# A fourth place for FFN weights, a PSUM column for the attention maxima, and the elu's lower branch moved on ScalarE

**Profiler page.** The page is one execution under the profiler, slowest core; times in us unless marked ns, Lnnn a source line. Parts: engine busy times, 40 slices in busy tenths (PEclk is TensorE's granted clock), DMA queues, the critical chain, the costliest instruction groups (busy, mean ns, idle before and its releaser), DMA issues.

```text
span 2348.3 us, 22315 instructions
## 1 busy us (share of the span) xinstructions
PE 1758.3 (75%) x9126; PEld 793.6 (34%) x9126; DVE 819.7 (35%) x1386; ACT 510.6 (22%) x757; POOL 331.8 (14%) x263
## 2 busy tenths in 40 slices
PE   5995677778999997676677786666676676677776
PEld 4663334445656543222222231222222222222232
DVE  6998999995323421101011111101001111122222
ACT  1222778786422021100011110100000010010010
POOL 1112677775340000000000000000000000000000
PEclk8997878889999998897899998888888989988987
DMA  5000211111050215999999999999999999999997
GB/s 165 1 1 18 73 60 60 47 54 47 33 133 0 108 54 208 425 425 425 425 425 425 425 411 425 425 424 425 426 417 425 425 389 425 425 420 425 425 425 294
DMA packets 125189, 649.66 MB, mean 277 GB/s; under 512 B 9832, under 2 KB 12916, under 8 KB 125087
## 3 DMA queue, kind: packets, MB, share of 16 engines
q1 hardware_dynamic: 123431, 645.87, 67.7%
q10 hardware_dynamic: 1656, 2.37, 0.4%
HBM read 640.37 MB, written 3.98 MB: 274 GB/s over the span
## 4 chain that ended last, share of the span: by engine, by line
DMA 46%; PE 29%; DVE 5%; ACT 4%; issue 3%; SPq 1%; POOL 1%; DVEq 0%; ACTq 0%
DMA arena<-in_L_ffn_w_dram 45%; PE ps L1847 6%; PE ps L1608 6%; PE ps L1813 5%; PE ps L1570 3%; PE ps L1657 2%; PE ps L1519 2%; ACT ps L702 1%; DVE arena L1108 1%; PE ps L1720 1%; DMA arena<-row_dram 1%; DVE ps L1067 1%; SPq L515 1%; ACT arena L693 1%; PE ps L1685 1%
## 5 line engine op out<-in xcount | busy, mean ns | idle before, releaser
L1813 PE MATMUL ps<-arena 128*32 128x512 f32 x2304 | 329.2, 714 | 220.9 <-DMA arena<-in_L_ffn_w_dram 214.3
L1847 PE MATMUL ps<-arena 128*32 128x384 f32 x3072 | 341.7, 597 | 161.0 <-DMA arena<-in_L_ffn_w_dram 160.8
L1519 PE MATMUL ps<-arena 125*97 125x313 f32 x640 | 231.4, 507 | 53.0 <-DVE arena L1108 47.1
L1847 PEld LDWEIGHTS ps<-arena 128*32 128x32 f32 x3072 | 104.7, 127 | 379.2 <-DMA arena<-in_L_ffn_w_dram 207.4
L574 POOL TENSOR_TENSOR arena<-arena 125x626 f32<-125x626 f32 x160 | 221.2, 1405 | 67.5 <-ACT arena L693 49.3
L1334 DVE SCALAR_TENSOR_TENSOR arena<-ps,arena 125x384 f32<-125x384 f32 x160 | 98.9, 618 | 368.2 <-PE ps L1720 365.9
L1813 PEld LDWEIGHTS ps<-arena 128*32 128x32 f32 x2304 | 75.2, 124 | 430.9 <-DMA arena<-in_L_ffn_w_dram 244.8
L1275 DVE RECIPROCAL arena<-ps 128x1 f32<-128x1 f32 x8 | 1.3, 168 | 510.4 <-PE ps L1685 510.4
L616 POOL COPY arena<-arena 128x384 f32<-128x384 f32 x14 | 6.7, 506 | 1177.3 <-PE ps L1813 860.3
L1519 PEld LDWEIGHTS ps<-arena 125*97 125x97 f32 x640 | 113.2, 191 | 156.5 <-DVE arena L1108 67.3
L702 ACT ACTIVATE ps<-arena 125x626 f32<-125x626 f32 x160 | 124.4, 778 | 73.7 <-DVE arena L1108 54.6
(11 more groups left out here) (239 smaller groups left out, 1629.6 us busy)
## 6 DMA issues: line engine op xcount, KB each, us to landing
arena<-in_L_ffn_w_dram SPq DMA_DIRECT2D x384, 1536.0 KB, 15.7
arena<-in_x_dram SPq DMA_DIRECT2D x2, 3360.0 KB
arena<-al_dram SPq DMA_DIRECT2D x16, 313.0 KB, 3.8
arena<-row_dram SPq DMA_DIRECT2D x16, 312.5 KB, 3.7
arena<-row_dram SPq DMA_DIRECT2D x16, 273.4 KB, 4.2
out_dram<-arena SPq DMA_DIRECT2D x5, 672.0 KB
arena<-in_L_ffn_phi_dram SPq DMA_DIRECT2D x1, 3072.0 KB, 28.1
arena<-in_L_gnn_W_dram ACTq DMA_DIRECT2D x6, 384.0 KB, 10.9
```

The source lines that it names most:

```text
L1519: last = m.matmul(OUTB[:, f, :], H1[:, k, b % HEADS, :], PR[u % 3][:, HS2 * f:HS2 * f + HS2], start=(k == 0), stop=(k == NT - 1))
L1813: last = m.matmul(ps[32 * q:32 * q + 32, j, :], XGS[:, k, q, PSLOT * b:PSLOT * b + 32], RG[slot][:, q, 512 * j:512 * j + 512], start=(u == ...
L1847: last = m.matmul(ps[32 * q:32 * q + 32, 3 + f, 0:HALF], HTS[:, 2 * k + j, q, PSLOT * b:PSLOT * b + 32], RG[slot][:, q, D * j + HALF * f:D ...
```

**Timings so far.**

- time, median of 3: 2348.13 us
- the profiled execution: time, span in its trace: 2350.17 us, 2348.3 us
- busy, share of the span: PE 75%, DVE 35%, ACT 22%, POOL 14%
- chain that ended last, by engine: DMA 46%, PE 29%, DVE 5%, ACT 4%, issue 3%
- largest line of that chain: DMA of the expert weights, 45%
- weight DMAs: 384 issues of 1536.0 KB, two to a fetch, 15.7 us to landing (median)
- 300 to 588 us, inside the 16 blocks: PE 227.55, DVE 247.15, ACT 222.19, POOL 196.58 us busy of 288

**Computes.**

```python
def gat_layer(x, W, a_src, a_dst, bias, src, dst, heads, out_c, concat):
    h = (x @ W).reshape(n, heads, out_c)
    al_s = jnp.einsum('nhc,hc->nh', h, a_src)
    al_d = jnp.einsum('nhc,hc->nh', h, a_dst)
    e = jax.nn.leaky_relu(al_s[src] + al_d[dst], 0.2)
    m = segment_max(e, dst)
    ex = jnp.exp(e - m[dst])
    z = segment_sum(ex, dst)
    alpha = ex / (z[dst] + 1e-16)
    out = segment_sum(h[src] * alpha[:, :, None], dst)
    ...
# gnn: out = gat(elu(gat(layernorm(x), heads=8, out_c=96)), heads=1, out_c=768);  x = x + out

# soft mixture of 64 experts with 16 slots each; m = 1250 nodes, d = 768, hidden 1536
logits = jnp.einsum('bmd,npd->bmnp', x, phi_n)
D = softmax(logits, axis=1)                       # over the nodes
C = softmax(logits.reshape(bsz, m, n * p), -1)    # over the 1024 slots
Xs = jnp.einsum('bmd,bmnp->bnpd', x, D)
hdn = layernorm(Xs) @ w1 + b1                     # w1: (64, 768, 1536) f32
Ys = gelu(hdn) @ w2 + b2                          # w2: (64, 1536, 768) f32
Y = jnp.einsum('bsd,bms->bmd', Ys, C);  x = x + Y
```

**Patch.** Fetch 3 gets a place of its own, used once: three quarters of it lie in the memory that the late half of the logits takes later (the logits are laid out by halves for this), one in memory of the first half of `phi`. It waits for the transposed `phi` and, for its last quarter, for the last early product of logits, no longer for a use of the ring. Later fetches go round the ring one place earlier. The column of maxima moves from SBUF to PSUM; of the three small operations behind it one becomes a `tensor_scalar` and one reads the PSUM column in place of an SBUF one. The lower branch (`below`) is issued after unit 8 in place of unit 5. Two semaphores become one, and the late maximum over slots is taken in two steps.

```diff
-        MCOL = at(SM + 448, HT, parts=NP)
+        MCOL = ps[0:NP, 1, 136:136 + HT]
...
-        L = at(L_OFF, NT, SLOTS, parts=NP)
+        L = at(L_OFF, 2, NT, 512, parts=NP)
...
+        XW = [at(RG_OFF - HID * (3 - q), HID) for q in range(3)] + [at(PHT_OFF + HID, HID)]
...
+        def turn_of(n):
+            return n if n < ONCE else n - 1
...
             def fetch(n):
-                k, b, slot = u // SUB, u % SUB, n % RING
+                k, b, slot = u // SUB, u % SUB, turn_of(n) % RING
+                if n == ONCE:
+                    for q in range(QUAD):
+                        if q == 0:
+                            sp.wait_ge(phT_psum, ST)
+                        if q == QUAD - 1:
+                            sp.wait_ge(l_psum, NT)
+                        sp.dma_start(XW[q], w1[g * GE + SUB * q + b, 128 * k:128 * k + 128, :]).then_inc(once_in, 16)
+                    return
                 if n == 0:
                     sp.wait_ge(o2_psum, NT)
-                elif n >= RING:
-                    sp.wait_ge(w_used, n - RING + 1)
+                elif n > ONCE:
+                    sp.wait_ge(w_used, n - RING if n < ONCE + 1 + RING else n - RING + 1)
...
-                    if k == 5 and b >= 2:
+                    if k == NT - 2 and b >= 2:
                         below(b - 2)
...
                 c.step(v.tensor_reduce(MCOL, PST(0, HT, 0)[0:NP], AX_X, ALU.max))
                 c.step(v.scalar_tensor_tensor(out=TCOL, in0=MCOL, scalar=1.0, in1=al, op0=ALU.mult, op1=ALU.add))
-                c.step(v.scalar_tensor_tensor(out=XCOL, in0=TCOL, scalar=SLOPE, in1=TCOL, op0=ALU.mult, op1=ALU.max))
-                return v.scalar_tensor_tensor(out=COLS[:, 0, :], in0=al, scalar=SLOPE, in1=XCOL, op0=ALU.mult, op1=ALU.subtract)
+                c.step(v.tensor_scalar(XCOL, TCOL, 0.0, SLOPE - 1, ALU.max, ALU.mult))
+                return v.scalar_tensor_tensor(out=COLS[:, 0, :], in0=MCOL, scalar=-SLOPE, in1=XCOL, op0=ALU.mult, op1=ALU.add)
...
             def slot_max(i):
-                c.step(v.tensor_reduce(RM[:, i:i + 1], L[:, i, :], AX_X, ALU.max))
+                c.step(v.tensor_reduce(RMH, L[:, :, i, :], AX_X, ALU.max))
+                c.step(v.tensor_reduce(RM[:, i:i + 1], RMH, AX_X, ALU.max))
```

More of the change, by code:

```diff
@@ L79 @@
 NPB = 3
+ONCE = RING
 class Chain:
@@ L253, in gnn_ffn @@
         PH = [at(PHT_OFF + KD * 512 * r, KD, 512) for r in range(2)]
+        XW = [at(RG_OFF - HID * (3 - q), HID) for q in range(3)] + [at(PHT_OFF + HID, HID)]
+        assert RG_OFF - 3 * HID >= L_OFF + 512 * NT
         XG = [at(PHT_OFF + D * r, KD, 128) for r in XSLOT]
@@ L285, in gnn_ffn @@
         CMN = at(SM + 730, FG)
+        RMH = at(SM + 734, 2, parts=NP)
         RSH = at(SM + 736, NT, 2, parts=NP)
@@ L329, in pairs, with group @@
             return v.rearrange("p (c n j) -> p c j n", j=2, n=128)[:, k // 2, k % 2, :]
+        def group(s):
+            return L[:, s // FG, :, 128 * (s % FG):128 * (s % FG) + 128]
+        def turn_of(n):
+            return n if n < ONCE else n - 1
         def sums_by(p):
@@ L368, in gnn_ffn @@
         b2row_in = sem("b2row_in"); phi_in = sem("phi_in"); par_in = sem("par_in");
-        ident_ready = sem("ident_ready"); iota_ready = sem("iota_ready"); cnt_zero = sem("cnt_zero")
+        ident_ready = sem("ident_ready"); cnt_zero = sem("cnt_zero")
         dve_c = sem("dve_c"); count_c = sem("count_c"); attend_c = sem("attend_c"); pool_c = sem("pool_c")
         span_ready = sem("span_ready"); span_all = sem("span_all"); windows_ready = sem("windows_ready")
-        edge_cast = sem("edge_cast"); edgeT_psum = sem("edgeT_psum"); av_psum = sem("av_psum"); mask_ready = sem("mask_ready"); a1_ready = sem("a1_ready");
+        edge_cast = sem("edge_cast"); edgeT_psum = sem("edgeT_psum"); av_psum = sem("av_psum"); a1_ready = sem("a1_ready");
         wT_psum = sem("wT_psum"); wT_ready = sem("wT_ready"); wa_psum = sem("wa_psum"); wa_ready = sem("wa_ready"); wa2_ready = sem("wa2_ready"); nb_ready = sem("nb_ready"); h1_ones = sem("h1_ones")
@@ L399, in gnn_ffn @@
         w_in = [sem(f"w_in{s}") for s in range(RING)]
-        w_used = sem("w_used"); xgs_zero = sem("xgs_zero"); xgs0_ready = sem("xgs0_ready"); xgs_ready = sem("xgs_ready"); hs_ready = sem("hs_ready")
+        once_in = sem("once_in"); w_used = sem("w_used"); xgs_zero = sem("xgs_zero"); xgs0_ready = sem("xgs0_ready"); xgs_ready = sem("xgs_ready"); hs_ready = sem("hs_ready")
         hT_psum = sem("hT_psum"); hb_ready = sem("hb_ready"); h_ready = sem("h_ready"); ys_ready = sem("ys_ready")
@@ L538, in _ @@
             c.step(g.affine_select(out=MASK, in_=MASK, compare_op=ALU.is_ge, fill=0.0, base=0, pattern=[[128, KD], [-HC, HEADS]], channel_multiplier=1))
-            g.affine_select(out=MASK, in_=MASK, compare_op=ALU.is_ge, fill=0.0, base=HC - 1, pattern=[[-128, KD], [HC, HEADS]], channel_multiplier=-1).then_inc(mask_ready, 1)
-            g.iota(IOI, pattern=[[1, NT * WIN]], base=1, channel_multiplier=0).then_inc(iota_ready, 1)
+            g.affine_select(out=MASK, in_=MASK, compare_op=ALU.is_ge, fill=0.0, base=HC - 1, pattern=[[-128, KD], [HC, HEADS]], channel_multiplier=-1).then_inc(ident_ready, 1)
+            g.iota(IOI, pattern=[[1, NT * WIN]], base=1, channel_multiplier=0).then_inc(ident_ready, 1)
             g.memset(at(CNT_OFF, NT * (NODES + WIN) // 2, parts=NP), 0.0).then_inc(cnt_zero, 1)
@@ L819, in logits @@
                 act.wait_ge(l_psum, i + 1)
-                a.copy(L[:, i, 0:512], ps[0:NP, 2 + i % 2, :]).then_inc(l_stored, 1)
+                a.copy(L[:, 0, i, :], ps[0:NP, 2 + i % 2, :]).then_inc(l_stored, 1)
             x_by_feature(0)
@@ L859, in late_logits @@
                 act.wait_ge(l_psum, NT + i + 1)
-                a.copy(L[:, i, 512:SLOTS], ps[0:NP, 7, :]).then_inc(l_stored, 1)
+                a.copy(L[:, 1, i, :], ps[0:NP, 7, :]).then_inc(l_stored, 1)
             def slot_sum(i):
@@ L866, in slot_sum @@
                         act.wait_ge(ce_ready, 2 * i + f)
-                    a.activation(JUNK, L[:, i, 512 * f:512 * f + 512], ACT.Exp, bias=RM[:, i:i + 1], accum_out=RSH[:, i, f:f + 1]).then_inc(ce_ready, 1)
+                    a.activation(JUNK, L[:, f, i, :], ACT.Exp, bias=RM[:, i:i + 1], accum_out=RSH[:, i, f:f + 1]).then_inc(ce_ready, 1)
             def hidden(e):
@@ L938, in _ @@
             c.step(v.tensor_copy(ACOL, ps[:, 5, 0:2 * KD]))
-            dve.wait_ge(mask_ready, 1)
+            dve.wait_ge(ident_ready, 2)
             for q in range(2):
@@ L947, in _ @@
             c.step(v.tensor_scalar(KEYA.rearrange("p g j -> p (g j)"), TA, float(WIN), 1.0, ALU.mult, ALU.add))
-            dve.wait_ge(iota_ready, 1)
+            dve.wait_ge(ident_ready, 3)
             c.step(v.tensor_copy(IOK, IOI))
@@ L1252, in _ @@
             for n in range(2):
-                v.tensor_tensor(rows_of(DC, n), rows_of(L, n)[:, :, 0:128], ps[0:NP, 2, 0:128].unsqueeze(1).to_broadcast([NP, HT, 128]),
+                v.tensor_tensor(rows_of(DC, n), rows_of(group(0), n), ps[0:NP, 2, 0:128].unsqueeze(1).to_broadcast([NP, HT, 128]),
                                 ALU.subtract).then_inc(d0_ready, 1)
@@ L1263, in less @@
                 dve.wait_ge(xs_psum, s)
-                v.tensor_tensor(DC, L[:, :, 128 * s:128 * s + 128], CMB[:, 128 * s:128 * s + 128].unsqueeze(1).to_broadcast([NP, NT, 128]),
+                v.tensor_tensor(DC, group(s), CMB[:, 128 * s:128 * s + 128].unsqueeze(1).to_broadcast([NP, NT, 128]),
                                 ALU.subtract).then_inc(ds_ready, 1)
@@ L1314, in combine_less @@
                     dve.wait_ge(cT_psum, e)
-                v.tensor_tensor(DC, L[:, :, 128 * e:128 * e + 128], RM.unsqueeze(2).to_broadcast([NP, NT, 128]), ALU.add).then_inc(cc_ready, 1)
+                v.tensor_tensor(DC, group(e), RM.unsqueeze(2).to_broadcast([NP, NT, 128]), ALU.add).then_inc(cc_ready, 1)
             def hidden(e):
@@ L1664, in turn_l @@
                 for k in range(FG):
-                    last = m.transpose(PSW(6 + i % 2, FG, NP)[:, k, :], L[:, i, 128 * k:128 * k + 128], IDENT[0:NP, 0:NP])
+                    last = m.transpose(PSW(6 + i % 2, FG, NP)[:, k, :], L[:, 0, i, 128 * k:128 * k + 128], IDENT[0:NP, 0:NP])
                 last.then_inc(lT_psum, 1)
@@ L1748, in late_turn @@
                 for k in range(FG):
-                    last = m.transpose(PSW(late_bank(i), FG, NP)[:, k, :], L[:, i, 512 + 128 * k:512 + 128 * k + 128], IDENT[0:NP, 0:NP])
+                    last = m.transpose(PSW(late_bank(i), FG, NP)[:, k, :], L[:, 1, i, 128 * k:128 * k + 128], IDENT[0:NP, 0:NP])
                 last.then_inc(lT_psum, 1)
@@ L1793, in landed @@
             def landed(n):
-                pe.wait_ge(w_in[n % RING], 32 * (n // RING) + 32)
+                t = turn_of(n)
+                if n == ONCE:
+                    pe.wait_ge(once_in, 16 * QUAD)
+                    return XW
+                pe.wait_ge(w_in[t % RING], 32 * (t // RING) + 32)
```

(9 more changed lines are left out.)

**Forecast.** The weight stream was taken to bound the experts and VectorE to pace the attention blocks. Gains of 7.4 (fetch), 17 (column) and 3 us (lower branch) summed to 27 us, giving 2321 us, range 2309 to 2338.

**Outcome.** Change in run time: -1.1%.

The changed kernel takes 2323.2 us (median; 2322.07 to 2323.89), the kernel before took 2347.77 us in the same series. The ratio is 0.9891, with a 95% interval of 0.9879 to 0.9904: faster by 1.1%. The profiled execution took 2322.07 us, its trace spans 2320.1 us.

The account below looks back on a forecast made before the run.

Parts of the forecast that it names:

- The fourth place for weights: Experts, bound by the weight stream: fetch 3 moves in the idle stretch, the end comes one fetch sooner, 7.4 us.
- Why the column was slow: Attention blocks: VectorE's three operations on 5 elements, smallest under 0.2 us, otherwise wait for GpSimd where both inputs lie in SBUF.
- How much a column gives: Attention blocks: about 2.6 us becomes 1.0 to 1.1 in 14 of 16 blocks, 22 us, counted as 17.
- The split, column 17 us and lower branch 3 us: Attention blocks: column in PSUM gives 17 us; moved branch some 0.2 us a block, as transposed sums bound next.
- the prediction's own block: Attention block in the earlier profile: transposed sums ready at 503.5 us, said to bound the shift column next.
- The slower side: Attention blocks: GpSimd waits stay, branch's 1.5 us delays elu and next exponential; 21 us lost against 7.4, 2362 us; chance 0.02.

**Why the prediction was right, and where a step of it failed.**

The prediction was 2321 us, from three gains: 7.4 us for a fourth place for weights, 17 for the new column of maxima and 3 for the move of the elu's lower branch. Measured were 2323.2 us, 24.6 us less than before. The sum was right, its split over the last two parts was not. The two parts in the attention blocks were put at 20 us together and brought 17 (the changed kernel without the fourth place for weights has a ratio of 0.9927). That this came near is luck: one part was too high by about as much as the other was too low.

**The fourth place for weights: right.** It was put at one fetch of 3.15 MB at 425 GB/s, 7.4 us, because the weights' stream stood still ahead of the experts and ran at full share behind them. With that part alone taken back the kernel lost 8.5 us by the ratios (0.9927 as against 0.9891), and its experts took 6.8 us more in the trace. That the extra fetch moves in the idle stretch ahead of the experts holds for its last quarter only, as the rest went out right behind the first three fetches; the gain does not hang on it.

**Why the column was slow: right.** The column is the three small operations that make the shifts from the maxima, once in a block. The small operations on 5 elements were read as waiting for GpSimd where both inputs lie in SBUF. With GpSimd's additions cut to 8 columns and nothing else changed, all three took 0.17 us each, 8.0 us in 16 columns in place of 35.0; with one input in PSUM they took 0.16 us beside full additions. The Trainium skill, "SBUF — State Buffer", section "Who interferes with whom", states this: a VectorE instruction with two SBUF inputs contends with a GpSimd instruction that reads SBUF, and one with at most one SBUF input, outside the 2-port modes, does not; by that rule, the traces agree. The same section names `tensor_scalar` among the operations that can enter a 2-port mode and then contend; here the one from SBUF to SBUF took 0.88 us on average beside the additions, which agrees with it, and the prediction had 0.7.

**How much a column gives: too high.** "About 2.6 us becomes 1.0 to 1.1", 22 us in 14 blocks, was not the average. Over the 14 columns that have additions beside them the three operations took 2.4 us and take 1.3, so 1.1 us a column and 16 us in all, before anything is held back elsewhere.

**The split, column 17 us and lower branch 3 us: wrong, and this is the step that failed.** The lower branch of the elu is two activations on ScalarE, and moving them was put at 0.2 us a block, because VectorE, once it came 0.8 us earlier, would wait for the transposed sums. It does so: that wait rose from 4.4 to 11.6 us. But the prediction's own block left more room: the sums were ready at 503.51 us and VectorE's product ended at 504.09, so some 0.5 us a block and not 0.2, about 7 us in 14 blocks by that one block. And moving the branch alone, one call from unit 5 to unit 8, with everything else as before, brought 13 to 15 us (ratio 0.9943, interval 0.9923 to 0.9962), and 18.6 us in the 16 blocks, as against 19.5 with the whole change. With the branch alone put back to unit 5 the changed kernel lost 11.5 us.

The new column brought less than 17 us. With the old column alone put back the changed kernel lost 5.6 us, barely outside the measurement, and its blocks grew by 6.5. Without the branch's move the new column shortened the blocks by 10.3 us. In the traces the two parts overlap, since both remove the same waits: the three operations take 35.0 us with neither, 24.1 or 21.7 with the branch moved (two kernels that are alike in the blocks), 17.5 with the new column, 19.3 or 18.4 with both. That the times overlap too is not shown.

**The main cause.** The largest part of the 24.6 us is the place of the lower branch on ScalarE, 11.5 us when it alone is put back and 13 to 15 when it alone is moved. It works in two ways at once. Ahead of the column its two activations, 1.5 us, no longer delay an exponential that VectorE needs (that wait fell from 28.4 to 11.5 us with the branch alone moved, of which longer waits for TensorE, 12.4 to 20.4 us, took back 8). Beside the column the same 1.5 us hold back the next Relu and with it GpSimd's next addition, just when VectorE runs the operations that GpSimd blocks (35.0 to 24.1 us).

These changes add up: 16.9 less 8.0 plus 10.9 is 19.8 us, as against 18.6 by which the blocks shrank. In each of the other kernels the same sum (with the elu's end, 4.5 us, where GpSimd's additions were cut) is within 2 us of what its blocks lost.

The second half had not been foreseen, and two kernels show it. With the branch cut to 8 of 626 columns at its old place, which frees ScalarE as well, the kernel gained 0.13% only, and the column rose to 37.5 us. With the same short branch at the new place the column took 34.9 us, the blocks were 15.9 us longer than with the full branch there, and the kernel was about 6 us slower (intervals 0.9959 to 0.9982 and 0.9923 to 0.9962): less work on ScalarE made it slower, because ScalarE then kept GpSimd fed. The traces show that step: of the second and third operations of the last 12 blocks none took over 0.17 us with the full branch moved, 5 of 24 did with the short one there and 16 of 24 in the kernel before.

**The slower side** needed the waits for GpSimd to stay in the two operations that read PSUM, and the branch's 1.5 us to reach the elu. Neither came: they took 0.16 us, VectorE waited for the branch once in 16 blocks, for 2.6 us, and its waits for the exponentials fell from 28.4 to 14.3 us.

What stays open is how much the new column adds once the branch is moved. By the blocks it is 0.9 to 8.3 us (309.0 and 307.2 with it, 309.9 and 315.5 without). By the times it is 5.6 us in one comparison, and 3.8 in another (0.9943 and 0.9927, whose intervals overlap). Two kernels with the same program in the blocks differ by 5.6 us there, so one trace of each can't settle it.

**What to carry to other kernels.**

Where VectorE paces a loop and its small operations vary between 0.17 and over 1 us, look what GpSimd does beside them: a PSUM input, or a moment at which GpSimd has nothing to do, removes the wait. An engine with slack is also a feeder: before its work is moved or cut, look at whom it would feed earlier, and whether that one stands in the way of the engine that paces. Two parts of a change that shorten the same wait may overlap, as in these traces (18.6 us and 10.3 us alone, 19.5 together in the blocks); so each is to be tried alone, and taken back alone. How far two traces of the same program differ (5.6 us in 310 here) says which differences are worth an explanation.

**What the runs showed of the hardware that was not expected.**

A kernel got slower by work taken away from an engine with slack: 1.5 us of ScalarE in each block, cut to 0.5, cost about 6 us (ratios 0.9943 and 0.9970, whose intervals just touch), with 10.7 us more on three VectorE operations of 5 elements. GpSimd's additions cost the blocks more than the whole change won back there: with them cut to 8 columns the blocks took 291.2 us in place of 328.5, of which the column gave 27.0 us (35.0 to 8.0) and the elu's end, the other operation with both inputs in SBUF, 4.5 us (18.3 to 13.8 in 16 calls). The wait lies inside the duration of the waiting instruction, so the profile shows it as a busy VectorE.

Such a wait can last longer than one addition. A block of the kernel before with the short branch at its old place:

```profile
353.38 4.23 POOL L574 TENSOR_TENSOR arena<-arena 125x626 f32<-125x626 f32 x3
...
354.47 3.17 DVE L1079 SCALAR_TENSOR_TENSOR arena<-arena 125x5 f32<-125x5 f32 x1
```

The operation on 5 elements began at 354.47 us, during the first of three additions of 1.3 to 1.5 us, and ended at 357.64, when the third did (357.61). Two additions that began after it went ahead of it.
